# Two layer norms on GpSimd: subtract and multiply in one instruction per column

**Profile.** How to read it: one execution, slowest core, us unless ns; L and a number is a source line. 1 busy time by engine, 2 the same in 40 slices (tenths; PEclk the granted TensorE clock), 3 DMA queues, 4 the chain that set the end, 5 groups by cost and what they waited for, 6 DMA issues and landing times.

```text
span 951.8 us, 25117 instructions
## 1 busy us (share of the span) xinstructions
PE 800.7 (84%) x8805; PEld 658.7 (69%) x8805; DVE 711.0 (75%) x1993; ACT 613.2 (64%) x1451; POOL 610.6 (64%) x697
## 2 busy tenths in 40 slices
PE   3799899999999999988999999898400998989995
PEld 2567677777777777776767767677300998889884
DVE  4677778897888888877798898987533676767674
ACT  2376576666767677665767667566100898889884
POOL 5426464458777786674877678586336577777775
PEclk9599899999999999998999999999555899999998
DMA  3354355346564565544546445362451333333330
GB/s 81 87 141 107 89 131 140 94 99 174 153 159 118 136 165 145 132 111 110 132 119 161 118 105 134 87 162 76 115 145 56 87 104 106 105 101 100 99 78 20
DMA packets 108266, 108.97 MB, mean 114 GB/s; under 512 B 15953, under 2 KB 75320, under 8 KB 108145
## 3 DMA queue, kind: packets, MB, share of 16 engines
q1 hardware_dynamic: 63265, 72.14, 30.9%
q10 hardware_dynamic: 35824, 18.10, 6.9%
q0 software_dynamic: 9056, 17.14, 6.0%
HBM read 27.15 MB, written 29.43 MB: 59 GB/s over the span
## 4 chain that ended last, share of the span: by engine, by line
PE 37%; DVE 24%; DMA 10%; issue 9%; ACT 7%; POOL 5%; SPq 5%; ACTq 2%; DVEq 0%; POOLq 0%
SPq L306 5%; DMA out_dram<-result,rows_in 4%; PE bank L1164 4%; PE bank L1156 4%; POOL out_dram L504 4%; PE bank L1120 4%; PE bank L1149 4%; PE bank L1212 3%; PE bank L1167 3%; DMA stack<-max_t 3%; PE bank L1122 3%; PE bank L1121 3%; DVE qk_parts L793 3%; PE bank L1181 2%; ACTq L578 2%
## 5 line engine op out<-in xcount | busy, mean ns | idle before, releaser
L504 POOL DMA_INDIRECT out_dram<-result,rows_in x155 | 153.6, 991 | 60.0 <-issue 41.0
L433 POOL TENSOR_TENSOR rstd<-var_eps,pow_half 128x8 f32<-128x8 f32 (+1 forms) x36 | 55.0, 1529 | 207.4 <-DVE var_eps L769 180.9
L798 DVE TENSOR_REDUCE row_max<-bank 128x8 bf16<-128x1024 f32 x128 | 156.1, 1219 | 41.0 <-PE bank L1149 41.0
L556 ACT ACTIVATE prob<-bank 128x1024 f32<-128x1024 f32 x128 | 131.3, 1026 | 67.8 <-PE bank L1156 67.1
L469 POOL DMA_INDIRECT placed<-payload,row_of x128 | 129.1, 1009 | 51.4 <-issue 35.5
L529 ACT ACTIVATE qk_parts<-bank 128x512 bf16<-128x512 f32 x128 | 76.5, 598 | 83.4 <-PE bank L1122 80.2
L793 DVE TENSOR_TENSOR qk_parts<-bank,qk_parts 128x512 bf16<-128x512 f32 x128 | 87.7, 685 | 43.4 <-ACT qk_parts L529 43.1
L695 ACT ACTIVATE act_h<-bank,pair_w 128x128 f32<-128x128 f32 x310 | 96.8, 363 | 16.2 <-PE bank L1370 15.8
L1120 PE MATMUL bank<-t_hi,w_hi 128*128 128x512 f32 x192 | 92.3, 481 | 16.6 <-DVE qk_parts L793 11.0
L1370 PE MATMUL bank<-in_t,pair_w 128*128 128x128 f32 x620 | 96.5, 279 | 0.0
L1381 PE MATMUL bank<-w_pairs,act_h 128*128 x620 | 95.4, 276 | 0.1
(11 more groups left out here) (155 smaller groups left out, 2062.7 us busy)
## 6 DMA issues: line engine op xcount, KB each, us to landing
stack<-qk_parts SPq DMA_DIRECT2D x384, 128.0 KB
placed<-blank ACTq DMA_DIRECT2D x31, 332.5 KB
rows_in<-placed SPq DMA_DIRECT2D x155, 66.5 KB
xres<-in_x_dram SPq DMA_DIRECT2D x32, 256.0 KB, 2.7
out_dram<-result,rows_in POOLq DMA_INDIRECT x155, 2.3
placed<-payload,row_of POOLq DMA_INDIRECT x128
w_pairs<-in_L_ffn_w_dram ACTq DMA_DIRECT2D x4, 448.0 KB, 4.9
b_pairs<-blank SPq DMA_DIRECT2D x1, 1777.8 KB
```

The lines of the kernel that those rows point to most:

```text
L504: nc.gpsimd.indirect_dma_start(out_rows, bass.IndirectOffsetOnAxis(ap=rows_in[:, t % RING_IN, NUMBER:ROW].bitcast(I32), axis=0), result[:, ...
L556: nc.scalar.activation(prob[:, c % 2], score_exp, ACT.Exp, scale=SCALE).then_inc(prob_ready, 1)
L798: nc.vector.tensor_reduce(row_max[:, c, :], score_max, AX_X, ALU.max).then_inc(max_done, 1)
```

**Old kernel.**

| | before |
|---|---|
| median of three runs | 943.95 us (943.5 to 951.97) |
| the profiled execution, its own time | 953.53 us |
| its span in the profile | 951.8 us |
| PE busy | 800.7 us, 84% |
| VectorE busy | 711.0 us, 75% |
| ScalarE busy | 613.2 us, 64% |
| GpSimd busy | 610.6 us, 64%, 697 instructions |
| granted TensorE clock, mean | 0.933 |

**Task.**

```python
def _ln_c(v, eps=1e-06):            # first norm of the input
    m = jnp.mean(v, axis=-1, keepdims=True)
    s = jnp.var(v, axis=-1, keepdims=True)
    return (v - m) / jnp.sqrt(s + eps)
...
# inside the attention: a second norm, with gamma and beta
x = (msa - mu) * jax.lax.rsqrt(var + LN_EPS) * ln_gamma + ln_beta
...
x = x + _L0_conv_ref(_ln_c(x), ...)
t = _to_tokens(x)
t = t + _L0_ffn_ref(_ln_t(t), ...)   # _ln_t: the norm of the tokens, eps 1e-05
```

**Modification.** In both norms the subtraction of the mean and the multiplication by the deviation, each one instruction over four columns with a broadcast operand, become four `tensor_scalar` instructions, one per column, with the mean and the deviation as per-partition scalars. In the first norm, a wait on the power's own semaphore count stands ahead of them; one semaphore step between the two operations is gone in both. Gamma, beta and all else stay as they were.

```diff
 def norm(g, k):
     tokens = xn[:, g % 2, :, :]
-    n = chained(nc.gpsimd.tensor_tensor(tokens, xres[:, slot(g), :, :], wide(mean[:, k, 0:COLS]), ALU.subtract))
-    pool.wait_ge(norm_step, n)
-    n = chained(nc.gpsimd.tensor_tensor(tokens, tokens, wide(rstd[:, k, 0:COLS]), ALU.mult))
-    pool.wait_ge(norm_step, n)
+    pool.wait_ge(norm_step, steps[0])
+    for c in range(COLS):
+        last = nc.gpsimd.tensor_scalar(xn[:, g % 2, c, :], xres[:, slot(g), c, :], mean[:, k, c:c + 1],
+                                       rstd[:, k, c:c + 1], ALU.subtract, ALU.mult)
+    pool.wait_ge(norm_step, chained(last))
...
 def normalize_again(m, k):
...
-    n = chained(nc.gpsimd.tensor_tensor(tokens, xres[:, slot(m), :, :], wide(mean[:, k, COLS:]), ALU.subtract))
-    pool.wait_ge(norm_step, n)
-    nc.gpsimd.tensor_tensor(tokens, tokens, wide(rstd[:, k, COLS:]), ALU.mult).then_inc(tn_ready, 1)
+    for c in range(COLS):
+        last = nc.gpsimd.tensor_scalar(payload[:, waiting(m), c, 0:P], xres[:, slot(m), c, :], mean[:, k, COLS + c:COLS + c + 1],
+                                       rstd[:, k, COLS + c:COLS + c + 1], ALU.subtract, ALU.mult)
+    last.then_inc(tn_ready, 1)
```

More of the change, by code:

```diff
@@ L447, in normalize_again @@
             def normalize_again(m, k):
-                tokens = payload[:, waiting(m), :, 0:P]
                 if m >= WAITING:
```

**Estimate beforehand.** GpSimd was not taken as the limit in the attention stage: some 30 us saved there goes nearly all to idle time, and about 1.5 us for a possible 9 us transpose gain enters the sum, giving 942.5 us, range 934 to 950.

**Effect.** New time over old: 1.0132, so slower.

| | before | after |
|---|---|---|
| median | 946.12 us (4 runs, 943.5 to 951.97) | 960.6 us (4 runs, 958.22 to 961.48) |
| ratio | | 1.0132, 95% interval 1.0102 to 1.0162 |
| span of the profiled execution | 951.8 us | 958.6 us |
| PE busy | 800.7 us | 794.9 us |
| GpSimd busy | 610.6 us | 679.6 us, 823 instructions |

The kernel became 1.3% slower. The profiled executions differ by less than the medians. In part this is because that of before had one iteration of 28.2 us (from the power at 423.26 to the next at 451.48), while the same iteration took 21.7 us in the kernel after.

The account below looks back on a forecast made before the run.

Parts of the forecast that it names:

- What bounds the kernel there: Attention stage: GpSimd is not the limit; only its normalised input comes close to TensorE, ready 0.3 us before the weight load.
- The 0.41 us of idle ahead of the transpose's weight load: TensorE's input transpose: mostly queueing behind matmuls; one chance in five of a GpSimd wait, returning up to 9 us.
- The cost of a column: Each norm on GpSimd: a 128x128 tensor_scalar takes 0.35 us, at most 0.45; four take 1.4 to 1.8 us against 2.1.
- The strongest way to the other side: Input norm: scalars from memory make columns cost 0.8 us; input 0.8 us after TensorE wants it, 29 times, about 965 us.
- GpSimd's work behind the handover is only idle time gained or lost: Over 61 norms, some 30 us of GpSimd time saved, nearly all of it added to idle time.

**Why the prediction missed, and on which side.**

The forecast was 942.5 us, within 934 to 950, with 0.11 for slower by over 1%; measured were 960.6 us, slower by 1.3%.

**The main cause.** The input norm on GpSimd got 1.08 us longer per group, where TensorE had about 0.3 us to spare, so TensorE waits 0.7 us for it in 26 groups, 18.5 us in all. With the normalised input handed over ahead of the addition of beta, some 1.35 us earlier, and GpSimd's work unchanged, the slower kernel took 948.06 us, 0.9998 of the time before (0.9966 to 1.003). A smaller part went another way: with that early handover in both kernels, the column form was still 3.2 us slower (948.16 against 944.99 us, means of ten runs; 0.5 to 5.8). The longer input norm also moved a GpSimd `tensor_tensor` onto a VectorE comparison, which rose from 291 to 1077 ns in six iterations. That this comparison makes up the 3.2 us fits the lengths of the iterations, but was not tested alone.

**What bounds the kernel there: right.** The forecast held that of all that GpSimd makes only the normalised input comes close to TensorE, with 0.3 us of slack. When the kernel before handed it over ahead of the addition of beta, it took 946.47 us, 0.9974 (0.9941 to 1.0008): no gain that can be told, so the input norm was not shown to be on the path.

**The 0.41 us of idle ahead of the transpose's weight load: right.** It was judged to be mostly queueing, not a wait for GpSimd. It stayed at 0.41 us in the column kernel with the early handover, where the input was ready 0.6 us before the load, and in the kernel before with the same edit. What it queues for was not tested. The forecast gave one chance in five to a gain of up to 9 us here; 9 us would be 0.990 of before, outside the interval of that last kernel.

**The cost of a column: wrong, and this is the step that failed.** The forecast put a `tensor_scalar` of 128x128 at 0.35 us, 0.45 as an upper bound, from a 128x4 `tensor_scalar` of one operation with a constant (248 ns) plus 1.6 ns per element taken from a `tensor_tensor` subtraction. Measured were 792 ns. In a kernel that did the token norm in five forms, the two-operation `tensor_scalar` ran at 3.4 ns per element, not 1.6, and its two per-partition scalars cost 150 ns per instruction. So four made 3.1 us against 2.1, not 1.4 to 1.8. The row of another operation was no bound for this one. The Trainium skill, page "GPSIMD Engine Reference", section 3.1, gives about 2.6 cycles per element for `tensor_tensor` at the 1.2 GHz of its section 1, an estimate of 2.2 ns; the multiplication by gamma, 1.28 us for 512 elements, agrees (2.1 ns if 0.2 us are fixed), and the subtraction with its broadcast operand, 1.03 us, does not (1.6 ns). This `tensor_scalar` is slower per element than either.

**The strongest way to the other side: nearly what happened, in part by luck.** It said that scalars taken from memory make a column cost 0.8 us, so that the input comes 1.1 us later and TensorE waits 0.8 us in 29 groups, 965 us. Measured were 0.79, 1.08, 0.7 in 26 groups, and 960.6 us. The path to TensorE was right. The reason for the 0.8 us was mostly not: with constants in place of the scalars a column still cost 0.64 us. What was also off is its weight, as slower by over 1% had a chance of only 0.11.

**GpSimd's work behind the handover is only idle time gained or lost: incomplete.** With the token norm alone changed the kernel took 942.28 us, 0.9917 of before (0.994 with all nine runs); with the input norm alone changed, 969.11 us, 1.0229, and so 8.5 us more than with both. The forecast had no term for VectorE. A running `tensor_tensor` of GpSimd holds up VectorE instructions with two SBUF inputs, and the change moved these meetings both ways: one VectorE comparison of the choice of experts fell from 691 to 332 ns, and another rose from 291 to 1077 ns.

Shown is that holding: in the kernel with the input norm alone changed, pushing the token norm's `tensor_tensor` back by a memset of 0.5 us brought the first comparison from 918 to 292 ns and its iteration from 22.01 to 21.41 us, while other VectorE instructions were then held longer and the total stayed. Not shown is that it makes up the whole gain of the token norm alone: the comparison accounts for 0.37 us in each of six iterations, some 2 us. The 8.5 us between the kernel with one norm changed and that with both are not accounted for in full either; the same comparison (918 against 332 ns) is 3.5 us of it.

**What to carry to other kernels.**

Before instructions on an engine that is "idle half the time" are exchanged, find the handover that another engine takes up soonest after it is ready, and count only what lies ahead of that: here a handover 1.08 us later, against 0.3 us of slack, cost about 12 us. On GpSimd, price a form from a row of that very operation, size and kind of scalar; fusing two wide `tensor_tensor` into narrow `tensor_scalar` lost, and even the wide fused form only drew level. And look at what VectorE does at the moment when a GpSimd `tensor_tensor` runs, since here its instructions with two SBUF inputs waited for it (0.29 us became 0.92 and 1.09). Moving such an instruction takes one meeting away and can make another.

**What the runs showed of the hardware that had not been expected.**

- GpSimd's two-operation float32 `tensor_scalar` took 644 ns for 128x128 and 1941 ns for 128x512 with constants, 792 and 2090 with two per-partition scalars: 3.4 ns per element. The multiplication by gamma, a `tensor_tensor` of 128x512, took 1278 ns.
- A GpSimd `tensor_tensor` of 128x512 held VectorE instructions with two SBUF inputs until it ended (0.29 us became 0.92 to 1.09). A `tensor_scalar` of 128x128 did not hold the same comparison (0.33 us, within a 0.79 us instruction), and neither did a memset (0.29 us). A `tensor_scalar` can itself become longer beside such a VectorE instruction (1.27 us instead of 0.80). For the token norm the longer GpSimd work was thus the one that disturbed VectorE less.
- Moving such a `tensor_tensor` by 0.5 us took the meeting away in one iteration and made others longer in the next two: 968.82 us against 969.11.
